# Two layer norms in blocks on ScalarE and VectorE, count pieces loaded at the drain, output in four stores

**Trace summary.** The page is one execution under the profiler, slowest core; times in us unless marked ns, Lnnn a source line. Parts: engine busy times, 40 slices in busy tenths (PEclk is TensorE's granted clock), DMA queues, the critical chain, the costliest instruction groups (busy, mean ns, idle before and its releaser), DMA issues.

```text
span 2928.1 us, 70828 instructions
## 1 busy us (share of the span) xinstructions
PE 2173.6 (74%) x13169; PEld 1693.1 (58%) x13170; DVE 1887.5 (64%) x8428; ACT 1233.2 (42%) x3697; POOL 1662.5 (57%) x1821
## 2 busy tenths in 40 slices
PE   5467777777777777687777777777777746999995
PEld 3256566666656666545666666666666534565553
DVE  4887777777777777557777777777777772020104
ACT  3245555555555555334555555555555530010000
POOL 2367777777777777627677777777777720000000
PEclk9789999999999999889899999999999977999997
DMA  5634444444444444954344444444444567647670
GB/s 192 215 97 118 116 117 118 119 116 116 118 118 119 115 119 114 116 199 115 109 116 115 119 117 118 117 117 120 116 121 116 111 66 300 285 204 309 248 301 22
DMA packets 277415, 417.63 MB, mean 143 GB/s; under 512 B 52684, under 2 KB 233222, under 8 KB 274296
## 3 DMA queue, kind: packets, MB, share of 16 engines
q1 hardware_dynamic: 218146, 297.85, 28.4%
q0 software_dynamic: 55440, 116.19, 19.7%
q10 hardware_dynamic: 3782, 3.04, 0.4%
HBM read 252.58 MB, written 164.30 MB: 142 GB/s over the span
## 4 chain that ended last, share of the span: by engine, by line
PE 27%; DVE 24%; issue 23%; DVEq 11%; ACT 8%; DMA 4%; POOL 1%; ACTq 1%; SPq 0%; POOLq 0%
PE bank L1378 14%; DVEq L822 5%; DVE oh_key L926 4%; DVE running L935 3%; DVE hT L906 3%; ACT shrink L1124 3%; ACT hT L1130 3%; DVE neg_max L918 3%; PE bank L1307 3%; PE bank L1322 3%; PE bank L1262 2%; DVE here L906 2%; DVE oh_low L924 2%; DMA msg<-table,stage 2%; DVE neg_old L909 2%
## 5 line engine op out<-in xcount | busy, mean ns | idle before, releaser
L527 POOL DMA_INDIRECT msg<-table,stage x1664 | 1574.9, 946 | 656.4 <-issue 488.5
L1122 ACT ACTIVATE hT<-hT,neg_max 128x256 f32<-128x256 f32 x832 | 422.3, 508 | 813.4 <-DVE neg_max L918 790.6
L1315 PE MATMUL bank<-ident,hT 128*128 128x128 f32 x1664 | 381.3, 313 | 377.7 <-ACT hT L1122 372.0
L1322 PE MATMUL bank<-msg,hT 128*128 128x130 f32 x3328 | 603.8, 308 | 1.6 <-ACT hT L1135 1.6
L1307 PE MATMUL bank<-ident,msg 128*128 128x128 f32 x3328 | 567.9, 297 | 20.3 <-DMA msg<-table,stage 20.3
L935 DVE SCALAR_TENSOR_TENSOR running<-running,keep,bank 128x200 f32<-128x200 f32 x1248 | 521.3, 418 | 9.5
L894 DVE SCALAR_TENSOR_TENSOR acc<-acc,shrink,bank 128x130 f32 x832 | 287.4, 345 | 355.2 <-PE bank L1322 249.8
L1307 PEld LDWEIGHTS bank<-ident,msg 128*128 128x128 f32 x3328 | 485.2, 209 | 41.3 <-DMA msg<-table,stage 25.4
L1315 PEld LDWEIGHTS bank<-ident,hT 128*128 128x128 f32 x1664 | 187.3, 151 | 543.7 <-ACT hT L1122 530.1
L1322 PEld LDWEIGHTS bank<-msg,hT 128*128 128x128 f32 x3328 | 483.3, 208 | 2.5 <-ACT hT L1135 2.5
L906 DVE CUSTOM_DVE_ANT_0 hT<-bank,hT 128x256 f32<-128x256 f32 x832 | 349.6, 420 | 109.0 <-ACT hT L1130 108.1
(11 more groups left out here) (248 smaller groups left out, 1637.0 us busy)
## 6 DMA issues: line engine op xcount, KB each, us to landing
counts<-running SPq DMA_DIRECT2D x1248, 100.0 KB
count_in<-counts SPq DMA_DIRECT2D x24, 4900.0 KB, 14.1
msg<-table,stage POOLq DMA_INDIRECT x1664
table<-rows_out SPq DMA_DIRECT2D x50, 520.0 KB, 3.0
erows<-edge_rows SPq DMA_DIRECT2D x208, 54.0 KB
edge_rows<-H SPq DMA_DIRECT2D x12, 512.0 KB, 6.5
out_dram<-hN SPq DMA_DIRECT2D x1, 1536.0 KB
Wsb<-in_L_gnn_W_dram ACTq DMA_DIRECT2D x2, 512.0 KB, 14.4
```

The costliest lines, as they stand in the source:

```text
L527: pool.indirect_dma_start(msg[:, k, t, 0:width], None, source, bass.IndirectOffsetOnAxis(ap=stage[:, column:column + 1], axis=0),).then_in ...
L1122: act.activation(prob[:, k % 2, :], logit[:, k % 2, :], ACT.Exp, bias=neg_max[:, m:m + 1]).then_inc(s.pd, 1)
L1315: ins = pe.transpose(bank[2 + k % 2][:, t * P:(t + 1) * P], prob[:, k % 2, t * P:(t + 1) * P], ident[:, :])
L1322: ins = pe.matmul(bank[4 + k % 2][:, 0:ROW], probT[:, k % 2, t * P:(t + 1) * P], msg[:, k, t, :], start=(t == 0), stop=(t == 1))
```

**Starting point.**

| | us |
|---|---|
| median of 3 runs | 2936.78 |
| the runs | 2936.66 to 2937.45 |
| the profiled execution | 2930.11 |
| its span in the profile | 2928.1 |
| attention layers, to the last addition into `acc` | 0 to about 2396 |
| first layer norm | about 2396 to 2433 |
| convolutions | about 2433 to 2900 |
| second layer norm, store | about 2900 to 2928 |

**Reference program.**

```python
x = layernorm(x + rgat(x))        # two attention layers over the edges, 8 relations, relu after each
x = layernorm(x + gcn(x))         # three graph convolutions with the same edges
def gcn(x):                       # norm[e] = dinv[src]*dinv[dst], dinv = 1/sqrt(degree + 1)
    h = batch_norm(relu(conv(x, W1, b1)))     # 128 -> 256
    h = batch_norm(relu(conv(h, W2, b2)))     # 256 -> 128
    return batch_norm(conv(h, W3, b3))        # 128 -> 128
```

**Change tried.** The first layer norm is cut into blocks. ACT divides `acc` by its denominator, one instruction for each of the 25 blocks, into `work`. DVE takes batches of five blocks: add the bias, one instruction for relu and the addition of `xN`, five `bn_stats` (moments of the even and the odd columns). After three batches (15 blocks) and again after the last two, it works out mean and reciprocal root for these blocks and writes `work` block by block, (x - mean) * scale with scale = 1/deviation * dinv. PE's first piece waits for each block of `work` (`s_work`). ACT normalizes `xN` itself afterwards. `dinv` is worked out first, and PE spreads it before the convolutions. The memory of `bias_bc` and `acc` moves to the end of the loop memory, and the first two pieces of `count_in` are loaded as soon as the last group is added and the counts are stored; the third waits for all of `work`. In the third convolution the normalization goes from DVE to ACT, and `bn_stats` follows each addition of `xN`. The last scaling is shared: DVE 14 blocks, ACT 11. The output goes in four pieces (and the last rows by themselves). Batch norm moments follow one piece behind instead of two.

```diff
+    LN_BATCH = 5
+    LN_FIRST = 3 * LN_BATCH
+    LN_BY_DVE = 14
+        ln_sums = sb("ln_sums", [P, NB, 6])
...
         degree_junk = hT[:, 8 * GROUP:8 * GROUP + STRETCHES]
+        bias_bc = lsb("bias_bc", [P, L, F])
+        acc_flat = lsb("acc", [P, (NB + 1) * ROW])
...
-            sp.wait_ge(CS.y, 1)
+            sp.wait_ge(LS[1].ad, NG)
             for n in range(3 * CHUNKS):
                 q = n % CHUNKS
+                if n == CHUNK_RING - 1:
+                    sp.wait_ge(s_work, NB)
                 at_least(sp, CS.sums, n - CHUNK_RING + 1)
...
-            sp.wait_ge(s_h, 1)
-            sp.dma_start(out[0:FULL * P, :].rearrange("(b p) f -> p b f", p=P), hN[:, 0:FULL, :]).then_inc(s_out, 16)
+            sp.wait_ge(s_h, LN_BY_DVE // 2)
+            store_out(0, LN_BY_DVE // 2)
+            sp.wait_ge(s_h_act, (NB - LN_BY_DVE) // 2)
+            store_out(LN_BY_DVE, LN_BY_DVE + (NB - LN_BY_DVE) // 2)
+            sp.wait_ge(s_h, LN_BY_DVE)
+            store_out(LN_BY_DVE // 2, LN_BY_DVE)
+            sp.wait_ge(s_h_act, NB - LN_BY_DVE)
+            store_out(LN_BY_DVE + (NB - LN_BY_DVE) // 2, FULL)
             sp.dma_start(out[FULL * P:N, :], hN[0:REST, FULL, :]).then_inc(s_out, 16)
...
+            def norm_factors(first, last, n):
+                b = slice(first, last)
+                m_even, v_even, m_odd, v_odd = (ln_sums[:, b, i] for i in (1, 2, 4, 5))
+                link(dve.tensor_tensor(mean[:, b], m_even, m_odd, ALU.add))
+                link(dve.tensor_tensor(shift[:, b], m_even, m_odd, ALU.subtract))
+                link(dve.tensor_tensor(rstd[:, b], v_even, v_odd, ALU.add))
+                link(dve.tensor_tensor(shift[:, b], shift[:, b], shift[:, b], ALU.mult))
+                link(dve.scalar_tensor_tensor(rstd[:, b], shift[:, b], F / 4.0, rstd[:, b], ALU.mult, ALU.add))
+                link(dve.tensor_scalar(rstd[:, b], rstd[:, b], 1.0 / F, EPS_LN, ALU.mult, ALU.add))
+                dve.engine_nop().then_inc(sq_req, 1)
+                link(dve.tensor_scalar(mean[:, b], mean[:, b], 0.5, None, ALU.mult))
+                dve.wait_ge(sq_done, n + 1)
+                link(dve.reciprocal(rstd[:, b], rstd[:, b]))
+                link(dve.scalar_tensor_tensor(shift[:, b], mean[:, b], -1.0, rstd[:, b], ALU.mult, ALU.mult))
...
-            dve.wait_ge(LS[1].rn, TL)
             dve.wait_ge(s_degree_end, 1)
-            link(dve.tensor_tensor(degree[:, :], bank[0][:, 0:NB], first_of[:, 0:NB], ALU.subtract))
+            link(dve.tensor_tensor(degree[:, :], bank[0][:, GROUP:GROUP + NB], first_of[:, 0:NB], ALU.subtract))
             link(dve.tensor_scalar(dinv[:, :], degree[:, :], 1.0, None, ALU.add))
-            square_root(1)
+            dve.engine_nop().then_inc(sq_req, 1)
+            link(dve.tensor_scalar(stat[:, 4, :], acc[:, 0:NB, F], 1e-16, None, ALU.add))
+            link(dve.reciprocal(stat[:, 5, :], stat[:, 4, :]))
+            dve.engine_nop().then_inc(s_rden, 1)
+            dve.wait_ge(sq_done, 1)
             link(dve.reciprocal(dinv[:, :], dinv[:, :]))
+            dve.engine_nop().then_inc(s_dinv, 1)
+            def residual(first):
+                b = slice(first, first + LN_BATCH)
+                dve.wait_ge(s_scaled_h, first + LN_BATCH)
+                link(dve.tensor_tensor(work[:, b, :], work[:, b, :],
+                                       bias_bc[:, L - 1, :].unsqueeze(1).to_broadcast([P, LN_BATCH, F]), ALU.add))
+                link(dve.scalar_tensor_tensor(xN[:, b, :], work[:, b, :], 0.0, xN[:, b, :], ALU.max, ALU.add))
+                for one in range(first, first + LN_BATCH):
+                    ins = dve.bn_stats(ln_sums[:, one, :], xN[:, one, :])
+                link(ins)
+            def convolution_input(first, last, n):
+                norm_factors(first, last, n)
+                link(dve.tensor_tensor(scale[:, first:last], rstd[:, first:last], dinv[:, first:last], ALU.mult))
+                for b in range(first, last):
+                    dve.tensor_scalar(work[:, b, :], xN[:, b, :], mean[:, b:b + 1], scale[:, b:b + 1],
+                                      ALU.subtract, ALU.mult).then_inc(s_work, 1)
+            for first in range(0, LN_FIRST, LN_BATCH):
+                residual(first)
+            convolution_input(0, LN_FIRST, 1)
+            for first in range(LN_FIRST, NB, LN_BATCH):
+                residual(first)
+            convolution_input(LN_FIRST, NB, 2)
...
-                normalize(0)
-                normalize(1)
+                if c < 2:
+                    normalize(0)
+                    normalize(1)
...
                         dve.tensor_tensor(hN[:, b0:b0 + nb, :], got, xN[:, b0:b0 + nb, :], ALU.add).then_inc(s.y2, 1)
+                        dve.wait_ge(s.y2, c * QN + q + 1)
+                        for b in range(b0, b0 + nb):
+                            ins = dve.bn_stats(ln_sums[:, b, :], hN[:, b, :])
                 dve.wait_ge(s.y2, (c + 1) * QN)
-            layer_norm(hN, hN, 5)
-            dve.engine_nop().then_inc(s_h, 1)
+            link(ins)
+            norm_factors(0, NB, 6)
+            dve.engine_nop().then_inc(s_ln, 1)
+            for b in range(LN_BY_DVE):
+                dve.tensor_scalar(hN[:, b, :], hN[:, b, :], mean[:, b:b + 1], rstd[:, b:b + 1],
+                                  ALU.subtract, ALU.mult).then_inc(s_h, 1)
...
-            square_root(0, stat[:, 1, :])
-            square_root(1, dinv[:, :])
+            square_root(0, dinv[:, :])
+            act.wait_ge(s_rden, 1)
+            for b in range(NB):
+                act.activation(work[:, b, :], acc[:, b, 0:F], ACT.Copy, scale=stat[:, 5, b:b + 1]).then_inc(s_scaled_h, 1)
+            square_root(1, stat[:, 1, 0:LN_FIRST])
             act.wait_ge(s_par, 16 * 15)
             for q, (o, n) in enumerate(NCH):
                 act.wait_ge(s_dinv_bc, q + 1)
                 act.activation(dinv_bc[:, o:o + n], bank[2 + q % 4][:, 0:n], ACT.Copy).then_inc(s_dinv_sb, 1)
+            square_root(2, stat[:, 1, LN_FIRST:NB])
+            for b in range(NB):
+                act.wait_ge(s_work, b + 1)
+                act.activation(xN[:, b, :], xN[:, b, :], ACT.Identity, bias=stat[:, 3, b:b + 1],
+                               scale=stat[:, 1, b:b + 1]).then_inc(s_xn, 1)
...
+                if c == 2:
+                    act.wait_ge(s.coef, 3)
+                    for o, n in NCH:
+                        act.activation(H1[:, 0, o:o + n], H1[:, 0, o:o + n], ACT.Identity, bias=bn_shift[:, 0:1],
+                                       scale=bn_scale[:, 0:1]).then_inc(s.bn_act, 1)
+            square_root(6, stat[:, 1, :])
+            act.wait_ge(s_ln, 1)
+            for b in range(LN_BY_DVE, NB):
+                act.activation(hN[:, b, :], hN[:, b, :], ACT.Identity, bias=stat[:, 3, b:b + 1],
+                               scale=stat[:, 1, b:b + 1]).then_inc(s_h_act, 1)
...
             pe.wait_ge(s_degree_first, 1)
+            later = bank[0][:, GROUP:GROUP + NB]
+            pe.matmul(later, shifted[:, P:2 * P], first_of[:, 0:NB], start=True, stop=False)
+            pe.matmul(later, shifted[:, 0:P], first_of[:, 1:NB + 1], start=False, stop=True).then_inc(s_degree_end, 1)
+            pe.wait_ge(s_dinv, 1)
             pe.wait_ge(LS[1].ad, NG)
...
-            pe.wait_ge(CS.y, 1)
             for q, (o, n) in enumerate(NCH):
                 at_least(pe, s_dinv_sb, q - 3)
...
                 for j in range(NB):
+                    if n == 0:
+                        pe.wait_ge(s_work, j + 1)
```

More of the change, by code:

```diff
@@ L85, in gnn_kernel @@
     assert CHUNKS * CHUNK_WINDOWS <= WINS and CHUNK <= 512
+    LN_BATCH = 5
+    LN_FIRST = 3 * LN_BATCH
+    LN_BY_DVE = 14
+    assert NB % LN_BATCH == 0 and P % 4 == 0 and LN_BY_DVE < FULL
     EPS_LN = 1e-5
@@ L259, in gnn_kernel @@
         dst_rows = H1_flat[:, 0:NB * STRETCH].bitcast(I32).rearrange("p (b e) -> p b e", e=STRETCH)
+        bias_bc = lsb("bias_bc", [P, L, F])
+        acc_flat = lsb("acc", [P, (NB + 1) * ROW])
+        acc = acc_flat[:, :].rearrange("p (b c) -> p b c", c=ROW)
         loop_memory.close()
@@ L290, in gnn_kernel @@
         sq_req, sq_done = sem("sq_req"), sem("sq_done")
-        s_h = sem("s_h")
+        s_h, s_h_act, s_ln = sem("s_h"), sem("s_h_act"), sem("s_ln")
+        s_rden, s_scaled_h, s_dinv, s_work, s_xn = (sem(n) for n in ("s_rden", "s_scaled_h", "s_dinv", "s_work", "s_xn"))
         LS = [LayerSignals(*(sem(f"L{l}_{name}") for name in LayerSignals._fields)) for l in range(L)]
@@ L446, in _, with store_out @@
                              ).then_inc(counts_in[n % CHUNK_RING], 16)
-            sp.wait_ge(s_h, 1)
-            sp.dma_start(out[0:FULL * P, :].rearrange("(b p) f -> p b f", p=P), hN[:, 0:FULL, :]).then_inc(s_out, 16)
+            def store_out(first, last):
+                sp.dma_start(out[first * P:last * P, :].rearrange("(b p) f -> p b f", p=P), hN[:, first:last, :]).then_inc(s_out, 16)
+            sp.wait_ge(s_h, LN_BY_DVE // 2)
```

(29 more changed lines are left out.)

21 lines of the change are left out of this document (8 added, 13 removed).

**Estimate beforehand.** The prediction saw a chain of waits: 52.4 us before the first matmul, then the second norm and store. Gains of 34.9 in front, 10.6 behind and 0.35 for moments sum to 45.9 us: 2936.8 to 2890.9 us, range 2884 to 2903.

**Effect.** Faster: a run takes 1.6% less time than it did.

The changed kernel takes 2887.49 us in the median of four runs (2883.47 to 2892.12), the kernel before 2936.72 (2931.85 to 2937.45). The ratio is 0.9835 with a 95% interval of 0.9821 to 0.9850, so the change wins 49.2 us by the medians (44 to 53 by the interval) where 45.9 were forecast. The four runs of either kernel lie 5.6 and 8.7 us apart, so the profile has to say where the time went. Both profiled executions are compared from one point on, the end of the last addition into `acc`, called E: 2396.28 before, 2396.00 after.

A forecast was written before the change was run, and what follows sets the result against it.

The forecast's parts named there:

- Loads: Ahead of PE's first piece: loads issued from 2398.0, then landing and POOL's additions, let PE start at 2413.6.
- DVE and ACT to the first root: First layer norm: DVE sets the pace, three batches of 2.8 us end at 2407.5, root done at 2409.1.
- rival B: Small bn_stats cost 0.47 us a step: 4.2 us before the first root, 7.0 in the third convolution; 2902 us, chance 0.12.
- The spread as a bound of its own: PE's spread of dinv waits for ACT's copy behind the root, ends at 2413.5; a later root moves PE one for one.
- PE doesn't run dry: First piece: blocks 16 to 25 of work ready from 2422.1, PE reaches block 16 at 2425.6; hidden, 3 us to spare.
- The clock: First piece: PE may start at the upper clock right behind the spread; gain 0 to 2 us, taken at 0.
- POOL beside DVE: First piece: POOL's four additions beside DVE's scalings and next batch cost 0.2 us more, PE starting about the same time.
- rival C: POOL shut out by DVE: its four additions make PE start 3.3 us later; 2894.2 us, or 2898; chance 0.10.
- The middle: From the first 100 matmuls to the last sum's scaling: one bn_stats saved in the second convolution, 0.17 us faster.
- The end: Third convolution to store: additions 4 us slower, norm by blocks and four store pieces instead of one; 10.6 us won.
- D: Loads don't begin early but wait for work: gain 8.5 us in front and 11 behind, 2917 us; chance 0.05.
- E, PE staying at the lower clock: PE stays at 1.2 GHz, 16.5 us more a piece; four pieces give 2957 us, slower than before; chance 0.04.

The follow-up runs named there:

- first20: Changed kernel with 20 blocks instead of 15 ahead of the first factors; first piece at E+20.39, 100 matmuls in 33.55 us.
- first_load_ahead: Changed kernel with the first count piece loaded ahead of the wait for the last stored counts; first piece at E+17.45, 100 matmuls in 33.19 us.
- copies_first_20: Changed kernel with 20 blocks ahead of the first factors and ACT's copies of the spread ahead of the root; first piece at E+17.58.
- copies_first: Changed kernel with ACT's copies of the spread dinv ahead of the first root; first piece at E+17.83, 100 matmuls in 35.27 us.
- late_loads: Changed kernel with all loads of the count pieces waiting for the whole of work, as before; 2919.25 us, ratio 0.9937 to the kernel before.
- first10: Changed kernel with 10 blocks instead of 15 ahead of the first factors; first piece at E+18.74, 100 matmuls in 36.11 us.
- loads_alone: Kernel before with only the early loads of the first two count pieces; 2927.03 us, ratio 0.9966 to the kernel before.
- seven_stores: Changed kernel with the output in six pieces and the last rows instead of four and the last rows; tail 27.5 us instead of 28.35.

**Why the prediction was right, and where not.**

- **Loads.** The path is right: issue at E+1.78, against 1.7 by the row of SP's waits. Landing took 14.37 us instead of 13.97, and with POOL's 0.3 this put PE's start at E+18.01 where E+17.4 was forecast. The second load, taken to land 11 us behind the first, let POOL begin 12.4 us behind it (2424.66 against 2412.23), still early for PE.
- **DVE and ACT to the first root.** Root done at 2408.70, forecast 2409.1 less the 0.28 of E. Form rows of the changed kernel: `bn_stats` on 128 columns 279 ns (0.28 taken), the blocks of ACT 386 and 477 (400 and 480 taken), so rival B fell with the profile.
- **The spread as a bound of its own.** Right: first20 and first_load_ahead start where the spread ends, within 0.2 us of what was expected, and copies_first_20 doesn't. In the changed kernel itself the load decides by 0.6 us, so "one for one" holds only beyond these 0.6.
- **PE doesn't run dry.** Right, and 25 waits cost nothing to be seen.
- **The clock.** This is the term that was mis-sized: taken as 0 with 2 us in the range, it was 1.76. The row of before showed the lower level after idling, and the new order put the spread against the piece. copies_first shows that it hangs on that: with 6.4 us without a matmul in front, the clock was 0.50 and the hundred took 35.27.
- **POOL beside DVE.** Taken at 0.2 us, measured 0.30 (1.73 against 1.43), and what I had not counted: DVE's 15 scalings took 4.57 us beside POOL and the load, and 3.94 in late_loads without them. The load is not the reason: the next ten took 2.65 us beside the second load, and 2.65 in late_loads with no load under way. On the path of PE are only POOL's 0.3. I called rival C unlikely from one row with short DVE instructions. As a mechanism it is real: 2.64 us in first10, 4.68 in loads_alone. It didn't decide because the additions fell among scalings of 0.34 us, and that was close to luck: the last ended at 2413.96, and the first instruction with two inputs of the next batch began at 2414.00. The Trainium skill, "SBUF — State Buffer", Who interferes with whom, says that a DVE instruction with two SBUF inputs contends with a GpSimd instruction that reads SBUF, and that one with at most one SBUF input, outside the modes that use both ports, does not. These rows agree: an addition stands still beside `tensor_tensor`, and they go on beside `tensor_reduce` and `bn_stats`.
- **The middle.** Forecast 0.17 less, measured 0.46 more. The `bn_stats` was won (3.68 us from the last scaling to the first normalization in the second convolution, now 3.53). What went against it is in the stretches where PE multiplies by the weights, and kernels with the same instructions there show that it is scatter. In the first convolution the chain has

```profile
2560.91 13.77 PE bank L1489 x96
```

in the changed kernel, at a mean clock of 0.79, and in seven_stores

```profile
2561.33 12.51 PE bank L1493 x96
```

at 0.87; before and loads_alone, with the same code there, have 13.42 and 12.30. The whole middle is 406.06 us in the changed kernel and 403.97 in seven_stores. When the clock rises within these matmuls is left open.
- **The end.** Right in every term to 0.3 us: 1.50 a part (1.49 taken), 2.4 from the last `bn_stats` to the first block (2.2), the store 8.84 from its first issue (8.76). The price of the slower additions was 3.8 us (4 forecast; the last moments are taken 15.2 us behind the scaling, where the last addition was done after 11.4), and what it buys is the norm: 4.3 us from there to the first issue, where 18.8 passed before.
- **Rivals.** D's order was run as late_loads: a piece at E+43.7, as D had it, so the early loads of the changed kernel are what separates the two. E, PE staying at the lower clock, didn't happen: the first piece ran at 1.00.
- **The sum.** That 46.2 stands so near 45.9 is in part luck: the start came 0.5 us late and the middle 0.6 us above the forecast, the end 0.2 short, and the clock, taken at 0, gave 1.8 back.

**What to carry to other kernels.**

Where a load and a computation stand one behind the other ahead of a busy engine, moving one of them wins little (8 us each here) and moving both wins much more (34): cost the paths to the meeting point each by itself before cutting one. List every path that ends there, small chores behind another engine's queue too, since that is what becomes the bound next. And ask what the engine that waits does in the last microseconds: a chore that ends right ahead of its work can be worth more there than out of the way.

**What the runs showed of the hardware that was not expected.**

A 1.6 MB store in rows of 512 bytes took 8.8 to 8.9 us from its first issue to the end of the span, in two, five, six or seven DMAs (8.83, 8.84, 8.94, 8.77). In these four kernels the end followed the first issue, at 22.1, 19.5, 18.5 and 18.7 us behind the last sum's scaling, and not the number of pieces. How early the first issue can be before the last piece decides was not tested further.

PE's clock in the first 3.5 us of the pieces was 0.50 in every kernel of the table in which PE had run no matmul for 4.3 to 26 us ahead of them (before, late_loads, first10 and the three with the copies first: 34.9 to 36.1 us for 100 matmuls). It was 0.83 to 1.00 in the four in which the spread ended less than 1 us ahead (1.00 in the changed kernel and loads_alone, 0.94 in first_load_ahead, 0.83 in first20: 32.9 to 33.6 us). It is worth 1.7 to 2.9 us against the changed kernel's hundred.
